# Products of the identity in TensorE's waits between the feed-forward and the second attention

## What was changed

A function `keep_busy` issues fp32 products of the identity with the first chunk of `xt` (128 partitions by 512 columns), into a PSUM bank that nobody reads afterwards before it is written anew. It is called with 1 ahead of the last chunk's transposes to tokens, with 4 ahead of those to features, and with 17 after the gate sums. The third block starts with 4 such products, and TensorE's wait for VectorE's first three instructions there (`s_cv`) moves behind the 72 tiles.

```diff
@@ -1202,6 +1202,10 @@
                     mm = pe.matmul(out[:, :], w1["wq" if kind == "q" else "wk"][:, :], xt[:, CHUNK[c]], start=True, stop=True)
                 mm.then_inc(s_jp, 1)
 
+            def keep_busy(bank, times):
+                for _ in range(times):
+                    pe.matmul(bank[:, :], ident[:, :], xt[:, CHUNK[0]], start=True, stop=True)
+
             to_tokens("n0", 0)
             to_features("n0", 0)
             for c in range(NQ):
@@ -1234,7 +1238,10 @@
                     project("v", c - 1)
             last_layer(NQ - 1)
             c = NQ - 1
+            pe.wait_ge(s_ga, NH * NQ)
+            keep_busy(ps_g[0], 1)
             to_tokens("n1", c)
+            keep_busy(ps_g[0], 4)
             to_features("n1", c)
             project("q", c)
             project("f", c)
@@ -1253,6 +1260,7 @@
                                        cgate[:, j * JB:(j + 1) * JB], start=j == 0, stop=j == NJ - 1,
                                        skip_group_check=True)
                 mm.then_inc(s_pp, 1)
+            keep_busy(ps_t, 17)
 
         @block.scalar
         def _(act):
@@ -1929,12 +1937,14 @@
                         mm = pe.matmul(tile, xt[:, (4 * c + t) * P:(4 * c + t + 1) * P], w_t[:, :], start=True, stop=True)
                 mm.then_inc(s_bp[bank], 1)
 
-            pe.wait_ge(s_cv, 3)
+            for _ in range(4):
+                pe.matmul(ps_e[:, 1, 1, :], ident[:, :], xt[:, 0:QC], start=True, stop=True)
             for n, op in enumerate(BEFORE):
                 ring(op)
                 if n in (8, 16, 24, 32):
                     weight_step(n // 8 - 1)
             pe.wait_ge(s_lc, 7)
+            pe.wait_ge(s_cv, 3)
             for turn, ops in enumerate(TURNS):
                 rest = list(ops)
                 for hh in range(HG):
```

## What the kernel has to compute

```python
x = L0_attn_x                                        # (1, 2048, 128) float32
x = layernorm(x + attn0(x))                          # 16 heads of 64, causal
h = silu(lin(x, w1)) * lin(x, w2)                    # ternary weights with scales, 512 hidden
h = gelu(lin(h, h1)); h = gelu(lin(h, h2))
x = layernorm(x + lin(h, w3))
# second attention: 16 heads of 8
q, k, v = x @ wq + bq, x @ wk + bk, x @ wv + bv
c = tanh(q @ wfq + bfq + (mean_over_tokens(q) @ wfg + bfg))
Pc = sigmoid(sum(c * up)) * S ; Z = sigmoid(sum(c * uz)) * S          # for each head and token
scores = q @ k.T / sqrt(8) - (j - Pc)**2 * 2 / Z**2
x = layernorm(x + softmax(scores) @ v @ wo + bo)
x = layernorm(x + x @ (W + low_rank).T + b)
```

## Baseline

| what | value |
|---|---|
| median of 3 runs | 1718.99 us |
| profiled execution | 1718.05 us, span 1716.1 us |
| mean granted TensorE clock | 0.958 |
| TensorE matmul busy | 1604.8 us (94%) |
| VectorE busy | 1224.8 us (71%) |
| ScalarE busy | 1074.3 us (63%) |
| GpSimd busy | 764.2 us (45%) |

### Profiler output for the unedited kernel

The page is one execution under the profiler, slowest core; times in us unless marked ns, Lnnn a source line. Parts: engine busy times, 40 slices in busy tenths (PEclk is TensorE's granted clock), DMA queues, the critical chain, the costliest instruction groups (busy, mean ns, idle before and its releaser), DMA issues. The chain is left out here.

```text
span 1716.1 us, 32583 instructions
## 1 busy us (share of the span) xinstructions
PE 1604.8 (94%) x12584; PEld 510.4 (30%) x12584; DVE 1224.8 (71%) x2620; ACT 1074.3 (63%) x1325; POOL 764.2 (45%) x467
## 2 busy tenths in 40 slices
PE   7899999999999999998699859999999999999996
PEld 3232333323232333322244412222222222222232
DVE  6767666675757666661467466889889898888965
ACT  2444554545454544444365436999999999998984
POOL 3577788878788788889224223000300030000012
PEclk8999999999999999999799865999999999999998
DMA  5000000000000000000202460111211122111000
GB/s 117 32 14 14 8 14 14 7 20 8 14 13 14 7 14 13 8 19 7 35 3 58 99 144 1 25 26 25 43 25 25 25 51 37 29 26 25 2 2 25
DMA packets 76509, 46.87 MB, mean 27 GB/s; under 512 B 22271, under 2 KB 75203, under 8 KB 76355
## 3 DMA queue, kind: packets, MB, share of 16 engines
q1 hardware_dynamic: 75010, 43.55, 12.2%
q10 hardware_dynamic: 1344, 1.25, 0.2%
HBM read 25.66 MB, written 9.31 MB: 20 GB/s over the span
## 5 line engine op out<-in xcount | busy, mean ns | idle before, releaser
L1762 ACT ACTIVATE probs<-ps_e 128x1024 f32<-128x1024 f32 x512 | 522.6, 1025 | 61.2 <-PE ps_e L1862 43.3
L369 POOL TENSOR_TENSOR acc<-acc,probs 128x1024 f32<-128x1024 f32 (+3 forms) x256 | 503.3, 1966 | 77.5 <-ACT probs L422 55.9
L422 ACT ACTIVATE probs<-ps_e 128x1024 f32<-128x1024 f32 (+1 forms) x320 | 285.9, 902 | 370.9 <-PE ps_e L591 123.5
L1999 DVE TENSOR_REDUCE maxpart<-ps_r 128x1 f32<-128x512 f32 x722 | 454.2, 683 | 47.4 <-PE ps_r L1834 47.4
L1872 PE MATMUL ps_o<-probs,v 128*9 128x256 f32 (+1 forms) x3952 | 314.1, 390 | 1.3 <-ACT probs L1762 1.3
L1834 PE MATMUL ps_r<-krows,qrows 60*128 60x512 bf16 x873 | 291.4, 396 | 20.7 <-DVE identb L1965 19.2
L608 PE MATMUL ps_o<-probs,v 128*64 128x512 f32 (+3 forms) x1280 | 307.4, 559 | 0.2 <-ACT pv_raw L429 0.2
L1862 PE MATMUL ps_e<-qrows,krows 62*128 62x512 bf16 x1024 | 298.4, 385 | 1.5 <-DMA qrows<-maxrow 0.9
L698 DVE TENSOR_REDUCE maxpart<-ps_x 128x2 f32<-128x1024 f32 x192 | 234.5, 1221 | 74.7 <-PE ps_x L516 74.7
L1695 POOL TENSOR_SCALAR nrows<-krows 60x4096 bf16<-60x4096 bf16 x3 | 31.6, 10549 | 323.4 <-DMA krows<-k_rows 323.3
L701 DVE CUSTOM_DVE_ANT_0 masked<-ps_x,later 128x128 f32<-128x128 f32 (+3 forms) x256 | 115.0, 486 | 61.3 <-PE ps_x L516 60.2
(11 more groups left out here) (319 smaller groups left out, 1676.1 us busy)
## 6 DMA issues: line engine op xcount, KB each, us to landing
qrows<-q_rows SPq DMA_DIRECT2D x64, 192.0 KB
rbc<-rden SPq DMA_DIRECT2D x128, 64.0 KB, 2.1
q_rows<-parts_q SPq DMA_DIRECT2D x24, 128.0 KB, 2.4
k_rows<-parts_k SPq DMA_DIRECT2D x24, 128.0 KB, 2.4
krows<-k_rows SPq DMA_DIRECT2D x16, 192.0 KB, 5.5
w_rows<-parts_w SPq DMA_DIRECT2D x6, 256.0 KB, 2.3
qrows<-a_rows SPq DMA_DIRECT2D x64, 24.0 KB
qrows<-w_rows SPq DMA_DIRECT2D x64, 24.0 KB
```

The source lines that it names most:

```text
L369: pool.tensor_tensor(acc[:, u % 2, :, o:], acc[:, u % 2, :, o:], probs[:, turn % RING, :, o:], ALU.add)\
L422: act.activation(probs[:, turn % RING, :, o:], ps_e[:, turn % 2, :, o:], ACT.Exp, scale=1.0 / math.sqrt(D0))\
L1762: act.activation(probs[:, HG * (turn % 2) + hh], ps_e[:, e % 2], ACT.Exp).then_inc(s_ex, 1)
L1999: dve.reduce_max(maxpart[:, at:at + 1], ps_r[:, k, :], AX.X).then_inc(s_bf[k], 1)
```

## Timing with the edit

Run time stayed within half a per cent, down by 0.23%.

The changed kernel takes 1715.56 us, the median of 11 runs (1713.25 to 1717.46), the kernel before, run beside it, 1720.2 us. The ratio is 0.9977, with a 95% interval of 0.9969 to 0.9984: 4.0 us less by the ratio (0.0023 x 1720), 2.8 to 5.3 us by the interval.

What follows compares the result with a forecast made beforehand. The prediction took a chain of dependent steps on several engines, with TensorE largely at 1.2 GHz, as the bound. Savings of 1.8 us at the stage's end and 0.6 us behind it made 2.4 us; forecast 1716.3 us, range 1706 to 1718.3.

Steps and rivals of the forecast that it cites:

- within 0.2%: Whole kernel: the changed kernel's time stays within 0.2% of the kernel before; chance 0.50.
- faster: Whole kernel: the changed kernel is faster than the one before, beyond the 0.2% band; chance 0.42.
- the forecast's sum: Stage's end and next stage's first tile: 1.8 us and 0.6 us saved, 2.4 us in all.
- A gain of 3.5 us up to the gate sums: Last chunk, clock kept up: transposes 0.5 us, query projection 1.05, until gate's bias 0.4, key and value projections 1.5.
- Only 1.8 us of it would reach the stage's end: Stage's end: SyncE's in-order queue, 4.75 us of issues starting only 1.7 us earlier, lets 1.8 of 3.5 us arrive.
- 0.6 us from the moved wait: Third block's start: the first tile no longer waits for the identity's copy, 0.6 us more saved.
- The clock falls before the large stretch of score tiles: Third block's first eight tiles: VectorE paces them, TensorE about a third busy with 60-row operands, so full clock is lost.
- Some 10 us if the clock held: Third block's 32 pairs of tiles: at full clock about 0.78 instead of 1.08 us each, some 10 us saved.
- The way to a slower kernel, fillers at 1.2 GHz: After the gate sums: 17 fillers take 29 instead of 14.6 us, delaying the stage's end, about 1729 us; slower: chance 0.08.

## Looking back

### Why the prediction was right or wrong

The prediction gave 1716.3 us, 1706 to 1718.3, with "within 0.2%" (0.50) just ahead of "faster" (0.42). It came out at 1715.56 us, ratio 0.9977: inside the range, and faster by slightly more than 0.2%. That the two times lie 0.7 us apart is in part luck: the kernel before took 1720.2 us beside the changed one, not the 1718.99 that the forecast started from. As savings they lie further apart: 2.4 us by the forecast's sum (which gives 1716.6 us; nothing in the sum accounts for the other 0.3), 4.0 us measured, with an interval of 2.8 to 5.3.

**The main cause.** The five products of the identity in the waits of 1.15 and 4.25 us ahead of the last chunk's transposes keep the clock at 2.4 GHz through the projections behind them. With these five alone the kernel took 1715.23 us beside 1719.27 (ratio 0.9981, 0.9971 to 0.9991); with the other 21 and the moved wait alone it took 1719.17 us (ratio 1.0001, 0.9991 to 1.001). The granted clock from 974 to 986 us is 0.51 in the second case; from 970 to 986 us it is 1.00 in the whole change and 0.58 before. In six traces of kernels with the five products the third block starts 35.89 to 36.62 us after the start of the last matmul of the last feed-forward layer, in two without them 39.19 and 39.43 us.

**A gain of 3.5 us up to the gate sums: right.** Measured from that last matmul, the gate sums start 13.26 instead of 16.57 us later, 3.3 us. The transposes bring 0.47 us of it (0.5 forecast), the query projection 0.94 (1.05), the way from there to the product for the gate's bias 0.44 (0.4), and the key and value projections 1.46 (1.5). The Trainium skill says in "TensorE: Matmul & The Clock Gate", section "What's actually happening", that the default state is throttled and activity releases the throttle; here fillers in the waits kept the throttle from coming, with 1.00 in place of 0.58 over 970 to 986 us.

**Only 1.8 us of it would reach the stage's end: wrong, and this is the step that mis-sized the result.** The forecast took SyncE's queue for the limit, since 4.75 us of issues for the rows of keys start only 1.7 us earlier and stores and loads come behind them in order. They did start only 1.4 us earlier (18.31 instead of 19.70 us after that last matmul). But before the change the queue had waited behind them for VectorE's and ScalarE's coefficients, from 996.31 us, the end of one pair of issues (995.36 + 0.95), to the next at 997.67 us. The later start used this slack up: in the changed kernel the same store is issued at 996.04 us, right behind its predecessor (995.06 + 0.93). The last store waits for VectorE's last subtraction in both kernels, 0.05 us behind its end, and it comes 29.66 instead of 32.97 us after the last feed-forward matmul. So the chain of VectorE and ScalarE from the gate sums on sets the stage's end, and not the queue: the third block starts 36.0 instead of 39.2 us after it, and 3.2 us arrive. The queue's issues had been added up without their waits.

**0.6 us from the moved wait: direction right, size off.** From the third block's start to its ninth tile it is 7.85 instead of 8.18 us, 0.33 us for the moved wait and the full clock together. The first tile comes only 0.11 us earlier (3.62 instead of 3.73 us after the start): it no longer waits for the copy of the identity, but the four fillers ahead of it hold TensorE until then (1007.26 to 1010.86 us). The other 0.22 us is the first tile's shorter time at full clock. Behind it nothing more is gained, because VectorE's reductions, 0.61 us each, pace the first eight tiles at either clock.

The sum with both terms as measured is 3.2 + 0.33 = 3.5 us instead of 2.4. It lies in the interval of 2.8 to 5.3 us.

**The clock falls before the large stretch of score tiles: right; the reason given is not shown.** The clock is 1.00 from 1014 to 1015 us and 0.57 from 1015 to 1016, where the ninth of the 72 tiles starts, and these other 64 tiles run at 0.50 as before, 34.4 us up to the transposes of the maxima. The reason given was that VectorE's pace leaves TensorE two thirds idle. The records show it busy for 0.67 of the last 1.00 us at full clock. With a product of 192 columns behind each of the eight tiles the ninth still took 0.38 us, so it ran at full clock, and tiles of 60 rows do not bring the clock down whatever stands between them. With 96 columns the records show no idle time, and the clock fell all the same, near 1013.9 us. What in these eight tiles decides it stays open.

**Some 10 us if the clock held: wrong.** The price of 0.78 us a pair counted only 0.68 us of VectorE and a handover. The 0.68 is the mean over the whole kernel; here a pair takes VectorE 0.69 us, and before the change it did two of them 0.72 us apart (1035.41 and 1036.13 us), so VectorE alone is not the miss. With the clock held at 1.00 and 96 columns behind each pair, a pair took 0.94 to 0.97 us and the kernel 1714.73 us (ratio 0.9973, 0.9963 to 0.9982). Where pairs ran at full clock without fillers, their distances were 0.87, 1.05 and 0.85 us, 0.92 on the mean, with TensorE waiting twice for a bank from VectorE: ScalarE's 0.60 us copy comes first, VectorE's 0.69 us follows it, and as far as three steps show, three banks don't hide the two. Against 1.08 us at 1.2 GHz that leaves about 5 us over 32 pairs (0.16 x 32), an estimate from three steps, before any filler is paid.

**The way to a slower kernel, fillers at 1.2 GHz, did not come in this change.** The 17 fillers ran in 14.86 us at full clock and ended at 1006.39 us, as SyncE issued the last of the stage's loads (1006.42) and 0.85 us before the third block. They find the clock up whether the five early fillers are there or not: before the change it was 1.00 from 988 to 996 us, during the gate sums and just after them, and without the five it was 1.00 from 994 to 1009 us. The threat is not empty, though: with fillers of 96 columns among the 72 tiles the clock fell and a pair took 1.64 us, and the kernel took 1734.9 us beside 1719.05.

### What to carry to other kernels

Where the engine with a clock gate waits a few microseconds inside a chain of dependent large products, products that nobody reads are worth their place if the chain behind them reaches the end. The worth is somewhat less than half of the durations at 1.2 GHz on that chain (here 0.46 of 1.12 us and 0.94 of 2.07 us), and here five of the 26 brought nearly all. Before fillers are put into a stretch that other engines pace, look at what the ring of buffers would allow at full clock, and at what the fillers cost if the clock falls nevertheless. When adding up an in-order queue, count its waits as well as its issues, since slack in it absorbs a late start, and ask what the last entry waits for.

### What the runs showed of the hardware that was not expected

A TensorE that the records show as busy all the time can stay at 1.2 GHz for 50 us: with 60- and 124-row bf16 tiles in pairs and fp32 products of 96 columns it was busy for 49.74 us of 50 (1016 to 1066 us) at a granted clock of 0.50. With products of 192 columns behind pairs of the same tiles, entered at full clock, the clock was 1.00 for 30 us of 30; with 192 columns behind the first eight tiles and 96 behind the pairs it was 1.00 for 28 us of 28. So the same pairs and fillers of 96 columns ran at either level, and in both traces it was the level at which they began. The mean clocks of all runs agree with the traces: 0.962 to 0.964 in the four runs of the first kernel, 0.977 to 0.980 in the ten of the last. Without fillers the pairs lost the full clock after four of them, near 1022.2 us, so a full clock at the start is not enough. The Trainium skill's page "TensorE: Matmul & The Clock Gate", section "What's actually happening", says that the gate is set by how busy the engine has been recently; in these runs the busy share of the profile's records does not tell the level, with 49.74 us of 50 at 0.50 and 26.92 us of 28 at 1.00.
